# Second layer's attention: order of clearing, splitting and loading changed; first layer's projection as a phase of its own

### Which function is being tuned?

```python
# layer 0: x = x + (linear attention + depthwise convolution) @ Wp + bp
#          x = x + quantised_linear(norm(norm(x)) * gamma + beta)
# layer 1, attention (16 heads of 8 features), cut:
def _L1_attn_ref(x, w_qkv, w_out, b_out):
    q, k, v = split(x @ w_qkv.T)
    q, k = _apply_rope(q), _apply_rope(k)
    attn = softmax(q @ k.T * 8 ** -0.5)
    return (attn @ v) @ w_out.T + b_out
x = x + _L1_attn_ref(_layernorm(x, axis=-1), L1_attn_w_qkv, L1_attn_w_out, L1_attn_b_out)
```

### What was edited?

In the second layer, keys are split before queries, and GpSimd takes over the subtraction that makes the lowest piece. The rows of group 0's buffers are cleared by GpSimd during the norm ahead of the split instead of during it. Group 0's keys of the first head, and its queries of the first chunk, are loaded from within the split as soon as they are stored; the other heads and chunks follow at the start of the attention, with a semaphore for each head's keys. Groups 1 and 2 are loaded after the maxima of blocks 0 and 1 have been laid out. In the first layer, the output projection, which ran inside the double norm of the feed-forward part, becomes a phase ahead of it.

```diff
@@ -171,16 +171,16 @@
 
 
 def layernorm(k, src, dst, eps, gain=None, bias=None, loads=(), late=(), late_landed=None, again=None, product=None, leave=None,
-              shift=None):
+              shift=None, fills=()):
 
 
 
 
     nc = k.nc
     spare = (k.s1, k.s2, k.s3, k.s4)
-    names = ("landed product_done left low_shifted high_shifted " + " ".join(n + "_0" for n in Norm.NAMES.split()) + " "
+    names = ("filled landed product_done left low_shifted high_shifted " + " ".join(n + "_0" for n in Norm.NAMES.split()) + " "
              + " ".join(n + "_1" for n in Norm.NAMES.split()))
-    with phase(nc, names, []) as (landed, product_done, left, low_shifted, high_shifted, *sems):
+    with phase(nc, names, []) as (filled, landed, product_done, left, low_shifted, high_shifted, *sems):
         if again:
             banks = ((2, 3), (4,), (5, 6), (7,)) if product else ((0, 1, 2), (3,), (4, 5, 6), (7,))
         else:
@@ -189,6 +189,11 @@
         second = Norm(sems[7:14], dst, *again, *banks[2:4]) if again else None
         start = 1 if product else 0
         with nc.Block() as block:
+            @block.gpsimd
+            def _(pool):
+                for tile, value in fills:
+                    pool.memset(tile, value).then_inc(filled, 1)
+
             @block.sync
             def _(sp):
                 for tile, dram in loads:
@@ -197,6 +202,8 @@
                     sp.dma_start(tile, dram).then_inc(late_landed, 16)
                 if loads:
                     sp.wait_ge(landed, 16 * len(loads))
+                if fills:
+                    sp.wait_ge(filled, len(fills))
 
             @block.tensor
             def _(pe):
@@ -446,10 +453,10 @@
                         dve.wait_ge(step_done, 3 * c + 2)
                         dve.wait_ge(middle_done, c + 1)
                         dve.tensor_tensor(part(y, c), part(y, c), part(k.s1, c), ALU.add).then_inc(step_done, 1)
-        layer0_ffn(k, A, lambda c: [(w[:, 3, :], part(y, c))], lambda dve, c, ps: add_to_x(k, c, vec[:, 4:5])(dve, ps))
-
-
-def layer0_ffn(k, A, product, leave):
+        project(k, [("vector", [(w[:, 3, :], part(y, c))], P, CH, add_to_x(k, c, vec[:, 4:5])) for c in range(NC)])
+
+
+def layer0_ffn(k, A):
 
     nc = k.nc
     QB, QEPS = 128.0, 1e-5
@@ -460,7 +467,7 @@
         st = ctx.enter_context(nc.sbuf_tensor("st_l0f", [P, 8], F32))
         layernorm(k, k.x, k.xn, 1e-5, loads=[
             (w[:, :], A["L0_ffn_weight"]), (vec[:, 0:1], A["L0_ffn_ln_gamma"]), (vec[:, 1:2], A["L0_ffn_ln_beta"])],
-            again=(k.xn, 1e-3, vec[:, 0:1], vec[:, 1:2]), product=product, leave=leave)
+            again=(k.xn, 1e-3, vec[:, 0:1], vec[:, 1:2]))
         with phase(nc, "step all_max beta_done", []) as (step, all_max, beta_done):
             with nc.Block() as block:
                 @block.tensor
@@ -612,30 +619,57 @@
     pool.wait_ge(cleared, before + 2)
 
 
-def split_into_bf16(k, qk_w, rope, temps, pieces, pieces_dram, qs, ks):
+def query_rows(pieces_dram, a, g):
+
+    return pieces_dram[0, a, 32 * g:32 * g + 32, :].rearrange("(j d) (c t) -> d c j t", d=8, t=CH)
+
+
+def key_rows(pieces_dram, b, g):
+
+    return pieces_dram[1, b, 32 * g:32 * g + 32, :].rearrange("(j d) t -> d j t", d=8)
+
+
+PIECE_PAIRS = [(a, b) for a in range(3) for b in range(3)]
+
+
+def split_into_bf16(k, qk_w, rope, temps, pieces, pieces_dram, qs, ks, first_keys, first_queries):
 
 
     nc = k.nc
-    units = [(m, c) for m in range(2) for c in range(NC)]
-    names = "straight_done turned_done by_cos by_sin rotated high_done rest_done middle_done low_done cleared stored"
+    units = [(m, c) for m in (1, 0) for c in range(NC)]
+    names = "straight_done turned_done by_cos by_sin rotated high_done rest_done middle_done low_done keys_stored query_stored stored"
     cos_part, sin_part, value, rest = (temps[:, 2 * n:2 * n + 2, :] for n in range(4))
     with phase(nc, names, []) as (straight_done, turned_done, by_cos, by_sin, rotated, high_done, rest_done, middle_done,
-                                     low_done, cleared, stored):
+                                     low_done, keys_stored, query_stored, stored):
         with nc.Block() as block:
             @block.gpsimd
             def _(pool):
 
-                clear_group(pool, qs, ks, 0, cleared, 0)
+                for n, (m, c) in enumerate(units):
+                    pool.wait_ge(middle_done, n + 1)
+                    pool.tensor_tensor(pieces[:, m, 2, CH * c:CH * (c + 1)], rest[:, n % 2, :],
+                                       pieces[:, m, 1, CH * c:CH * (c + 1)], ALU.subtract).then_inc(low_done, 1)
 
             @block.sync
             def _(sp):
                 for n, (m, c) in enumerate(units):
+                    if n == NC + 1:
+                        sp.wait_ge(keys_stored, 16 * NC)
+                        for a, b in PIECE_PAIRS:
+                            r = 24 * a + 8 * b
+                            sp.dma_start(ks[r:r + 8, 0, 0, :], key_rows(pieces_dram, b, 0)[:, 0, :]).then_inc(first_keys[0], 16)
+                    if n == NC + 2:
+                        sp.wait_ge(query_stored, 16)
+                        for a, b in PIECE_PAIRS:
+                            r = 24 * a + 8 * b
+                            sp.dma_start(qs[r:r + 8, 0, 0, :, :], query_rows(pieces_dram, a, 0)[:, 0, :, :]).then_inc(first_queries, 16)
                     sp.wait_ge(high_done, n + 1)
                     sp.wait_ge(middle_done, n + 1)
                     sp.wait_ge(low_done, n + 1)
                     there = pieces_dram[m, :, :, CH * c:CH * (c + 1)].rearrange("a p t -> p a t")
-                    sp.dma_start(there, pieces[:, m, :, CH * c:CH * (c + 1)]).then_inc(stored, 16)
-                sp.wait_ge(stored, 16 * len(units))
+                    sp.dma_start(there, pieces[:, m, :, CH * c:CH * (c + 1)])\
+                        .then_inc(keys_stored if m else query_stored if c == 0 else stored, 16)
+                sp.wait_ge(stored, 16 * (NC - 1))
 
             @block.tensor
             def _(pe):
@@ -648,7 +682,7 @@
 
             @block.vector
             def _(dve):
-                for n in range(len(units) + 2):
+                for n in range(len(units) + 1):
                     if n < len(units):
                         m, c = units[n]
                         dve.wait_ge(straight_done, n + 1)
@@ -670,12 +704,6 @@
                             dve.wait_ge(low_done, u - 1)
                         dve.tensor_tensor(rest[:, u % 2, :], value[:, u % 2, :], pieces[:, m, 0, CH * c:CH * (c + 1)],
                                           ALU.subtract).then_inc(rest_done, 1)
-                    if n >= 2:
-                        u = n - 2
-                        m, c = units[u]
-                        dve.wait_ge(middle_done, u + 1)
-                        dve.tensor_tensor(pieces[:, m, 2, CH * c:CH * (c + 1)], rest[:, u % 2, :],
-                                          pieces[:, m, 1, CH * c:CH * (c + 1)], ALU.subtract).then_inc(low_done, 1)
 
             @block.scalar
             def _(act):
@@ -735,7 +763,7 @@
     return order
 
 
-def grouped_attention(k, pieces_dram, v_w, v_pad, mixed_heads, qs, ks):
+def grouped_attention(k, pieces_dram, v_w, v_pad, mixed_heads, qs, ks, first_keys, first_queries):
 
 
 
@@ -775,6 +803,10 @@
             else:
                 eng.wait_ge(top_found, found(before[1], before[2]))
 
+        def loads_through(g):
+
+            return 16 * sum(27 if n == 0 else 18 for n in range(g % BUFS, g + 1, BUFS))
+
         def finished(b):
 
             return mixed_heads[:, b // NC, CH * (b % NC):CH * (b % NC + 1)]
@@ -799,18 +831,19 @@
                     if g >= BUFS:
 
                         sp.wait_ge(scored, steps * NC * (g - BUFS + 1))
-                    for a in range(3):
-                        q_src = pieces_dram[0, a, 32 * g:32 * g + 32, :].rearrange("(j d) (c t) -> d c j t", d=8, t=CH)
-                        k_src = pieces_dram[1, :, 32 * g:32 * g + 32, :].rearrange("b (j d) t -> b d j t", d=8)
-                        for b in range(3):
-                            r = 24 * a + 8 * b
-                            sp.dma_start(qs[r:r + 8, g % BUFS, :, :, :], q_src).then_inc(loaded[g % BUFS], 16)
-                            sp.dma_start(ks[r:r + 8, g % BUFS, :, :], k_src[b]).then_inc(loaded[g % BUFS], 16)
-
-                for g in range(BUFS):
-                    if g:
-                        sp.wait_ge(zeros_set, 2 * g)
-                    load_group(g)
+                    for a, b in PIECE_PAIRS:
+                        r = 24 * a + 8 * b
+                        sp.dma_start(qs[r:r + 8, g % BUFS, :, :, :], query_rows(pieces_dram, a, g)).then_inc(loaded[g % BUFS], 16)
+                        sp.dma_start(ks[r:r + 8, g % BUFS, :, :], key_rows(pieces_dram, b, g)).then_inc(loaded[g % BUFS], 16)
+
+                for j in range(1, 4):
+                    for a, b in PIECE_PAIRS:
```

(27 more changed lines are left out.)

### What did one profiled run look like?

One profiled execution on the slowest core, in us unless ns is written; L12 is line 12 of the kernel. 1 busy time (PEld: TensorE's weight loads), 2 busy tenths in 40 slices (PEclk: granted clock), 3 DMA queues, 4 the chain that ended last, 5 costly groups with the idle time before them and its releaser, 6 DMA issues. The chain is left out here.

```text
span 3375.8 us, 43633 instructions
## 1 busy us (share of the span) xinstructions
PE 2927.7 (87%) x15334; PEld 1346.2 (40%) x15334; DVE 2063.5 (61%) x3754; ACT 1739.2 (52%) x3498; POOL 367.0 (11%) x307
## 2 busy tenths in 40 slices
PE   6546999999997898988865699999999999969999
PEld 3211223322222373364322445545455454434444
DVE  4455999999953863964453376676666765733222
ACT  4304666666673563554432365575665755732222
POOL 0220000000002520520000201011010010004000
PEclk8757999999998998998887799999999999989999
DMA  0251020000001001100012211011010110034000
GB/s 21 74 58 20 1 26 4 1 1 1 1 1 46 26 2 42 34 2 7 10 61 62 51 26 38 1 39 30 10 38 9 30 38 1 1 101 75 0 0 13
DMA packets 70460, 84.68 MB, mean 25 GB/s; under 512 B 13242, under 2 KB 55652, under 8 KB 69732
## 3 DMA queue, kind: packets, MB, share of 16 engines
q1 hardware_dynamic: 64932, 74.56, 10.4%
q10 hardware_dynamic: 5312, 7.34, 0.7%
HBM read 52.23 MB, written 4.26 MB: 17 GB/s over the span
## 5 line engine op out<-in xcount | busy, mean ns | idle before, releaser
L897 ACT ACTIVATE probs_t<-psum 128x1024 f32<-128x1024 f32 x512 | 497.9, 1021 | 337.4 <-PE psum L878 337.2
L921 DVE TENSOR_REDUCE tops<-psum 128x1 f32<-128x512 f32 x960 | 606.8, 684 | 92.9 <-PE psum L851 89.3
L1845 ACT ACTIVATE probs<-psum,neg_max,unscale_l3a 128x512 f32<-128x512 f32 (+3 forms) x640 | 452.2, 713 | 114.1 <-DVE neg_max L1891 112.3
L1882 DVE TENSOR_REDUCE tops<-psum 128x1 f32<-128x512 f32 (+2 forms) x576 | 351.3, 619 | 164.7 <-PE psum L1736 161.7
L1763 PE MATMUL psum<-mats,probs 128*128 128x128 f32 x2176 | 335.1, 278 | 14.1 <-ACT probs L1845 4.9
L851 PE MATMUL psum<-ks_l1a,qs_l1a 96*128 96x512 bf16 x960 | 334.3, 388 | 3.7 <-DVE tops L921 3.7
L878 PE MATMUL psum<-qs_l1a,ks_l1a 99*128 99x512 bf16 x1024 | 305.0, 380 | 32.6 <-DMA qs_l1a<-max_pieces 31.8
L1763 PEld LDWEIGHTS psum<-mats,probs 128*128 128x128 f32 x2176 | 253.4, 141 | 178.0 <-issue 61.3
L1711 PE MATMUL psum<-probs_t,scratch 128*64 128x512 f32 (+3 forms) x1280 | 313.3, 555 | 4.9 <-ACT probs_t L1859 3.9
L867 PE MATMUL psum<-probs_t,scratch 128*32 128x512 f32 x2048 | 272.7, 605 | 0.6 <-ACT probs_t L897 0.6
L1732 PE MATMUL psum<-scratch,q_parts 128*128 128x512 f16 (+3 forms) x640 | 225.3, 352 | 52.2 <-ACT probs L1845 35.7
(11 more groups left out here) (348 smaller groups left out, 4475.4 us busy)
## 6 DMA issues: line engine op xcount, KB each, us to landing
xpos<-in_const_xpos SPq DMA_DIRECT2D x8, 1024.0 KB, 6.7
q_parts<-halves SPq DMA_DIRECT2D x128, 64.0 KB
scratch<-halves SPq DMA_DIRECT2D x128, 64.0 KB
k_low<-halves SPq DMA_DIRECT2D x128, 64.0 KB
xe_l3f<-combine_dram SPq DMA_DIRECT2D x4, 2048.0 KB, 14.6
qs_l1a<-pieces_dram SPq DMA_DIRECT2D x36, 128.0 KB
ks_l1a<-pieces_dram SPq DMA_DIRECT2D x36, 128.0 KB
w_l2f<-in_L_ffn_w ACTq DMA_DIRECT2D x2, 2048.0 KB, 11.2
```

The source lines that it names most:

```text
L897: act.activation(probs_t[:, n % 4, :], k.psum[:, 2 * CH * (n % 2):2 * CH * (n % 2) + 2 * CH], ACT.Exp, scale=8.0 ** -0.5).then_inc(exped, 1)
L921: dve.tensor_reduce(tops[:, b % 2, m // NC, m % NC:m % NC + 1], ring_bank(e), AX.X, ALU.max)\
L1845: act.activation(probs[:, b % 2, n % 4, CH * j:CH * j + w], k.bank(c % S_BANKS, w), ACT.Exp, scale=unscale[:, h:h + 1], bias=neg_max[:, n ...
L1882: dve.tensor_reduce(tops[:, n % 2, j:j + 1], bank, AX.X, ALU.max).then_inc(part_max, 1)
```

### How fast was the old version?

| | |
|---|---|
| time, median of 3 runs | 3374.54 us (3373.56 to 3378.91) |
| the profiled execution | 3377.6 us, span 3375.8 us |
| TensorE busy | 2927.7 us (87%) |
| VectorE / ScalarE / GpSimd busy | 2063.5 / 1739.2 / 367.0 us |
| mean granted clock of TensorE | 0.935 |
| from 166 to 205 us | TensorE 2.75 us busy, clock 0.53, DMA 57 GB/s |
| from 205 to 240 us | TensorE 27.53 us busy, VectorE 34.65 us, clock 0.50, DMA 58 GB/s |

### What was expected?

The prediction saw TensorE waiting for loads at the second layer's attention start, and a chain of short dependent instructions in the first layer's feed-forward part: 30 + 31 + 6 = 67 us, 3374.5 - 67 = 3307 us, range 3294 to 3328.

### Did it help?

Change in run time: -2.3%.

The changed kernel takes 3298.85 us (median; 3297.46 to 3299.47), the kernel before 3374.05 us beside it: 75.2 us less, ratio 0.9774, 95% interval 0.9757 to 0.9791. The profiled execution took 3298.26 us, span 3296.5 us.

The account below looks back on a forecast made before the run.

Parts of the forecast that it names:

- The two waits: Start of second layer's attention: TensorE's wait for group 0's loads gains 30 us, the small transfers' wait 31 us.
- The start of the maxima: Second layer's attention: maxima start near 172 us instead of 202.25, 30 us gained.
- 1.5 us more for the norm: Norm ahead of the second layer's split: clearing on GpSimd lengthens it by 1.5 us.
- 3.5 us more for the split: Second layer's split: loads issued between stores lengthen it by about 3.5 us, though VectorE has one operation less per unit.
- The step that was mis-sized: Second layer's split: about 3.5 us longer from loads between stores, despite one VectorE operation less per unit.
- The remaining loads of group 0: Second layer's attention: remaining heads and queries, 1.77 MB, land in some 31 us while the maxima run.
- The first layer: First layer's feed-forward part: projection and double norm taken apart need 30 us instead of 36.4, gaining 6 us.
- forecast sum of 67: Whole kernel: 30 us first wait, 31 us second wait and 6 us first layer, together 67 us gained.
- What was feared: Attention blocks 1 and 2: small transfers queue behind a deferred group's 40 us loads; a miss costs a few us each.

### Why was the prediction right, and where its terms were off?

The kernel was forecast at 3307 us (3294 to 3328) and took 3298.85 us: direction and main cause were right, and the time came out 8 us below the point. The traces divide the 79.3 us between the two spans as follows (the profiled execution of before lay 3.5 us above its median, so that the medians differ by 75.2 us).

| stretch | before, us | after, us | change |
|---|---|---|---|
| start to the first layer's projection (same code) | 55.1 | 56.4 | +1.3 |
| projection and double norm | 36.4 | 27.7 | -8.7 |
| quantised product, to the next norm | 19.8 | 19.6 | -0.2 |
| norm ahead of the split, with the clearing after | 13.6 | 14.8 | +1.3 |
| split | 34.0 | 34.8 | +0.8 |
| values, to the first maxima | 43.4 | 7.8 | -35.6 |
| maxima, to the first score step | 81.7 | 48.8 | -32.8 |
| first step to the last exponential | 732.8 | 733.6 | +0.8 |
| from there to layer 1's first local scores | 152.8 | 146.3 | -6.5 |
| the rest | 2206.3 | 2206.7 | +0.4 |

The first stretch shows the noise of a single trace: in the eight traces, all with the same code there, it lasted 54.8 to 59.2 us.

**Main cause: one DMA queue that served loads before they were needed.** Two waits of TensorE, 38.2 us for group 0's loads and 31.8 us for three small transfers that stood behind the loads of groups 1 and 2, are gone, and these two stretches give 68.4 of the 79.3 us. That the deferral removes the second wait was shown by itself: with the deferral alone, the first score step started at 250.0 us instead of 283.9, and the kernel took 3345.20 us (ratio 0.9914, 0.9889 to 0.9939).

**The two waits were added up as if each were worth its own idle time; that is right only because both parts of the change were made.** With the early loads and everything else of the change, but the groups 1 and 2 loaded up front as before, the maxima started 43.6 us earlier than before the change and the first step 28.2 us earlier, 8.0 us of them from the phases ahead: the wait for the small transfers grew from 31.8 to 48.0 us, because it ends with the queue's last load, whenever the maxima were ready. That kernel took 3338.62 us, some 40 us more than the changed one, where the second wait's own idle time would have said 32. So deferral is worth more behind the early loads (40 us) than alone (31 us), and the early loads, worth some 20 us without the deferral, pay in full only with it.

**The start of the maxima.** Forecast were 1.5 us more for the norm, because GpSimd's clearing outlasts it (measured 1.3), and 3.5 us more for the split, because loads stand between its stores (measured 0.8). The step that was mis-sized is the second, one figure for two effects. With the subtraction put back on VectorE, and all else as changed, the split took 36.5 us, 2.5 us more than before: that is what the new order and the loads cost (the last stores stand behind nine query loads, which are issued in 3.3 us). With the subtraction on GpSimd it took 34.8 us, so the moved operation gave 1.7 us back.

The 1.3 us of the norm are set by the clearing alone. The norm's last operation ended 3.8 us before the clearing did:

```profile
110.54 6.92 POOL L195 MEMSET ks_l1a<- 64x8192 bf16 x1
...
112.94 0.69 DVE L167 TENSOR_TENSOR xnpad<-psum,scratch 128x512 f32<-128x512 f32 x1 [0.63 <-ACT scratch L163]
```

The norm itself had become 2.8 us shorter, because TensorE began it at its full clock (the first four products took 1.96 us, 3.75 before; over the phase 0.93 was granted, 0.75 before), and that gain lies unused behind the clearing: in the kernel with fewer PSUM banks in the first layer, where these products took 3.61 us, the phase lasted the same 14.8 us.

The remaining loads of group 0 were priced at 57 GB/s, the rate of the large ones; as loads of 32 KB they ran at 92 GB/s in the kernel that loads groups 1 and 2 up front.

**The first layer.** Forecast were 6 us, from a double norm of 21.8 us in another layer; measured were 8.7 us, with a norm of 19.9 us. The other layer's norm began with TensorE at half its clock (four products in 3.75 us, here 1.96 us). Why the fused form was slow the prediction did not say. PSUM, the memory that TensorE writes its products to, has eight banks here, and the fused projection takes some of them. The double norm apart, but confined to the banks that the fused form left it (two and one for each half instead of three and one), took 31.1 us in one run: the lack of banks, not the projection in the chain, made it slow. With only the projection put back into the norm, the two together took 36.5 us again, and the kernel 3308.27 us.

**What the prediction did not have.** Layer 1's feed-forward part (the second layer's) became 6.5 us shorter, in code that is the same. GpSimd's first tensor-tensor operation of the program stood 7.1 us idle there, with VectorE waiting behind it (14.09 us, and 7.15 in the changed kernel). The change gives GpSimd such operations in the split, so this pause is spent earlier, while GpSimd has to wait for its input anyway (its first one there had been idle for 9.96 us, and started 0.09 us after its input). Shown in both directions: with the subtraction back on VectorE the pause returned (7.57 us) and the kernel took 3305.12 us; with one 32x8 operation added early to the kernel before, the pause moved there and the kernel took 3368.03 us, 6.7 us less (ratio 0.9980, 0.9964 to 0.9996). The stretch from the last exponential to layer 1's first local scores lasted 152.8 to 155.9 us in the three traces with the pause in it and 146.3 to 148.9 us in the five without. Nothing in the prediction bore on this. Of the 12.3 us by which the traces' 79.3 us exceed the forecast sum of 67, it is 6.5; the first layer and the split add 2.7 us each.

**What was feared did not come.** The prediction counted it as a risk that the small transfers of later blocks would wait behind a deferred group's loads. Those of block 1 were issued at 246.1 us, some 4 us after group 1's loads had ended, and from 210 to 420 us no engine waits for a transfer; from the first step to the last exponential the attention took 733.6 us, 732.8 before.

### What carries over to other kernels?

On a queue that serves in order, a transfer's place among its neighbours is its price: put what the next instruction needs first, in pieces as small as it needs, and let later buffers follow behind the small transfers of the path. Idle times that end on the same queue are not separate terms: ask where the queue ends, and expect the gain of one cure to turn into a longer next wait until both are made. A fused phase is to be compared with the phases apart on its PSUM banks too, since what it takes from the others can cost more than a barrier.

### What did the runs show of the hardware that was not expected?

**GpSimd's first tensor-tensor operation.** Where it followed memsets with nothing else to wait for, it came 6.8 to 7.6 us late, once in each of four kernels (7.09 us before, 6.8 with the deferral alone, 7.57 with the subtraction on VectorE, 6.96 with the small operation added). What fills this time no run shows, nor whether it needs the partition all-reduce that GpSimd had run in the first layer in each of these kernels. The Trainium skill, "GPSIMD Engine Reference", section 2.1 Instruction dispatch, says that the first call to a freshly loaded kernel pays about 6 us for loading its code, with no instruction to be seen in a profile; the traces agree that nothing is shown, and measure 6.8 to 7.6 us.

**VectorE's addition beside GpSimd's subtraction.** In the split, VectorE's addition of two SBUF tiles takes 1.16 us when GpSimd's subtraction runs beside it, and 0.69 us with the subtraction on VectorE. Timeline of the changed kernel:

```profile
130.25 0.68 DVE L691 TENSOR_TENSOR mixed_heads_l1a<-psum,mixed_heads_l1a 128x512 f32<-128x512 f32 x1
130.47 1.16 POOL L650 TENSOR_TENSOR scratch<-mixed_heads_l1a,scratch 128x512 bf16<-128x512 f32 x1 [1.89 <-ACT scratch L719]
131.02 1.16 DVE L697 TENSOR_TENSOR mixed_heads_l1a<-mixed_heads_l1a 128x512 f32<-128x512 f32 x1
```

The multiplication that reads one operand from PSUM (L691) overlaps GpSimd and keeps its 0.68 us; the addition ends 0.55 us after GpSimd does, so that most of its own 0.69 us lies behind GpSimd's end. So an operation of 0.69 us less on VectorE shortened the split's unit only from 3.2 to 3.05 us. The Trainium skill, "SBUF — State Buffer", section Who interferes with whom, says that a VectorE instruction with two SBUF inputs contends with a GpSimd instruction that reads SBUF, and not with one that only writes it. The traces agree: in the kernel before, where GpSimd ran memsets during the split, the same addition took 0.69 us.

**Rate of the loads.** In the kernel that loads groups 1 and 2 up front, loads of 128 KB, each into eight partitions, moved 59 GB/s with the DMA engines busy for 0.54 of their time (172 to 252 us); the loads of 32 KB into eight partitions moved 92 GB/s at 0.32 (151 to 169 us). Why the larger ones are slower was not tried.
